# A share of c's products on GpSimd, six PSUM banks while no expert tiles run, and a reordered start

### Which function is being tuned?

```python
def _L0_xattn_ref(k, v, q, ssm_kernel, D, head_dim):
    ...
    kv = jnp.einsum('bhil,bhjl->bijhl', k_, v_)
    ...
    out = y + kv * D[None, None, None, :, None]      # y: kv convolved with the kernel
    out = jnp.einsum('bijhl,bhil->bjhl', out, q_)
    ...
def _L0_ffn_ref(hidden_states, router_w, Wa, Wb):
    ...
    rw, selected_experts = jax.lax.top_k(routing_weights, TOP_K)
    ...
    for e in range(N_EXPERTS):
        out = out + combine[:, e, None] * (x @ Wa[e] @ Wb[e])
    ...
x = x + _L0_xattn_ref(ctx_2048, ctx_2048, _layernorm(x, axis=-1), L0_xattn_ssm_kernel, L0_xattn_D, 8)
x = x + _L0_ffn_ref(_layernorm(x, axis=-1), L0_ffn_router_w, L0_ffn_Wa, L0_ffn_Wb)
```

### What was edited?

Products of c: those with the third and the opposite channel are made by GpSimd, a head ahead, those with the first two stay with VectorE. The units of the first 19 stages (no tiles yet) go through six banks instead of three. In these stages VectorE makes the own products ahead of the second-half sums, weighs two more units ahead of these too, and looks up slots later; TensorE counts ranks behind unit 4 and takes unit 5 ahead of turning the last result. At the start the taps and skip terms come as one array by the first load, the Toeplitz matrix is loaded earlier, other loads later, GpSimd does one power on constants at once, fewer moments stand ahead of the first units, and the experts' weights are loaded over eight stages instead of four.

```diff
+FREE = NU * opens(0)
+ALL_BANKS = YB + 3
+def bank_of(no):
+    return no % ALL_BANKS if no < FREE else no % YB
...
+        unit_ps = [*y_ps, xg_ps, h_ps, o_ps]
...
             def load_c(h):
                 if h >= 2:
                     sp.wait_ge(s_prod, h - 1)
+                    sp.wait_ge(s_near, h - 1)
...
+            sp.dma_start(taps_mem[:, P:PAD + 1], taps).then_inc(s_taps, 16)
             load_x(0)
             sp.dma_start(cst[:, 0:K_UP], consts[:, 0:K_UP]).then_inc(s_first, 16)
             load_c_row(0)
             load_c(0)
+            sp.wait_ge(s_padd, 1)
+            sp.dma_start(padded, kp).then_inc(s_padw, 16)
             load_x(1)
+            sp.wait_ge(s_padw, 16)
+            load_toeplitz(0)
+            load_c_row(1)
             load_c(1)
...
             def weights(s):
-                n = s - 3
-                if 0 <= n < NB:
+                n, inner = divmod(s - 3, 2)
+                if 0 <= n < NB and inner == 0:
...
+            def products(h):
+                c, p = c_in[:, h % 2], pair[:, h % 2]
+                own = c[:, :, 0:CH]
+                pool.wait_ge(s_c[h % 2], 16 * (h // 2 + 1))
+                if h >= 2:
+                    pool.wait_ge(s_y, NU * (h - 1))
+                nc.gpsimd.tensor_tensor(p[:, :, 2 * CH:D0], own, c[:, :, 3 * B:3 * B + CH], ALU.mult)
+                nc.gpsimd.tensor_tensor(p[:, :, D4:REC], c[:, :, 0:CH // 2], c[:, :, CH // 2:CH], ALU.mult).then_inc(s_prod, 1)
...
             for s in range(END):
+                if 2 <= s + 1 < H:
+                    products(s + 1)
...
-            for h in range(1, 4):
-                moments1(h, 1)
+            moments1(1, 1)
             norm_q(1)
+            for h in range(2, 4):
+                moments1(h, 2)
...
             def convolve(h, u):
...
                     pe.wait_ge(s_prod, h + 1)
+                    pe.wait_ge(s_near, h + 1)
...
-                if no >= YB:
-                    pe.wait_ge(s_wt, no - YB + 1)
+                if bank_free(no):
+                    pe.wait_ge(s_wt, bank_free(no))
...
-            def products(h):
+            def near_products(h):
...
-                nc.vector.tensor_tensor(p[:, :, 0:D0].rearrange("p n (d c) -> p n d c", d=3), repeated(own), shifted(own, B), ALU.mult)
-                nc.vector.tensor_tensor(p[:, :, D4:REC], c[:, :, 0:CH // 2], c[:, :, CH // 2:CH], ALU.mult).then_inc(s_prod, 1)
+                ahead = bass.AP(own.tensor, own.offset + B, [own.ap[0], own.ap[1], [B, 2], [1, CH]])
+                nc.vector.tensor_tensor(p[:, :, 0:2 * CH].rearrange("p n (d c) -> p n d c", d=2), own.unsqueeze(2).to_broadcast([P, NB, 2, CH]), ahead,
+                                        ALU.mult).then_inc(s_near, 1)
...
-                if 1 <= s <= H:
+                if opens(0) <= s <= H:
                     sum_pairs(s - 1, 1)
                 if s + 1 < ALONE:
                     own_products(s + 1)
...
                     weigh(s, 2)
                     weigh(s, 3)
+                if 1 <= s < opens(0):
+                    sum_pairs(s - 1, 1)
...
```

More of the change, by code:

```diff
@@ L209, with bank_free, tile_bank_free, build @@
 BATCHES = {1: (4, 8)} | {4 * b - 3: (4 * b, 4 * b + 4) for b in range(2, NQ)}
+FREE = NU * opens(0)
+ALL_BANKS = YB + 3
+def bank_of(no):
+    return no % ALL_BANKS if no < FREE else no % YB
+def bank_free(no):
+    return max([i + 1 for i in range(max(0, no - 2 * ALL_BANKS), no) if bank_of(i) == bank_of(no)], default=0)
+def tile_bank_free(bank):
+    return max(i + 1 for i in range(FREE) if bank_of(i) == bank)
 def batch_count(h):
-    return 1 if h == 0 else 2 if h < 4 else 2 + h // 4
-def build(nc, x_t, x_turned, c_t, c_flat, taps, skip, w_r, w_a, w_b, consts, out_t):
+    return h + 1 if h < 2 else 3 if h < 4 else 3 + h // 4
+def build(nc, x_t, x_turned, c_t, c_flat, taps, w_r, w_a, w_b, consts, out_t):
     padded = nc.dram_tensor("padded_taps", [H, PAD], F32, kind="Internal").ap()
@@ L240, in build @@
         wr, wr_c = sb("wr", [P, NB, E]), sb("wr_centred", [P, NB, E])
-        skips = sb("skips", [H, 1])
         x = sb("x", [P, H, L])
@@ L251, in build @@
         strips = wt[:, :, 0:W0].rearrange("p n (d c) -> p n d c", d=3)
-        kp = wt[0:H].rearrange("p n c -> p (n c)")[:, 0:PAD]
+        taps_mem = wt[0:H].rearrange("p n c -> p (n c)")
+        kp, skips = taps_mem[:, 0:PAD], taps_mem[:, PAD:PAD + 1]
         x2t = sb("x2_turned", [P, NB, CH])
@@ L303, in build @@
         s_cr, s_cT, s_own, s_d0, s_prod = sem("c_row_loaded"), sem("c_less_sum"), sem("channel_sums"), sem("own_products"), sem("products")
+        s_near = sem("near_products")
         s_qn, s_qT, s_qev, s_qs = sem("q_normed"), sem("q_turned"), sem("q_evacuated"), sem("q_sums")
@@ L421, in _ @@
             load_c(0)
+            sp.wait_ge(s_padd, 1)
+            sp.dma_start(padded, kp).then_inc(s_padw, 16)
             load_x(1)
+            sp.wait_ge(s_padw, 16)
+            load_toeplitz(0)
+            load_c_row(1)
             load_c(1)
-            load_c_row(1)
             sp.dma_start(wr[:], w_r.rearrange("(c p) e -> p c e", p=P)).then_inc(s_wr, 16)
@@ L427, in _ @@
             load_x(2)
-            load_x(3)
-            sp.wait_ge(s_padw, 16)
             load_x_turned(0)
-            for h in range(4, 8):
+            for h in range(3, 8):
                 load_x(h)
             def weights(s):
-                n = s - 3
-                if 0 <= n < NB:
+                n, inner = divmod(s - 3, 2)
+                if 0 <= n < NB and inner == 0:
                     sp.dma_start(wa[:, :, n, :], w_a[:, n * P:(n + 1) * P, :].rearrange("e p n -> p e n")).then_inc(s_wa, 16)
+                elif 0 <= n < NB:
                     part = slice(2 * n, 2 * n + 2)
@@ L529, in fetch @@
                                                  bass.IndirectOffsetOnAxis(out_of[:, k, h:h + 1], 0)).then_inc(s_g[i], 16)
+            def products(h):
[6 more added lines that the diff above has]
+                nc.gpsimd.tensor_tensor(p[:, :, D4:REC], c[:, :, 0:CH // 2], c[:, :, CH // 2:CH], ALU.mult).then_inc(s_prod, 1)
             nc.gpsimd.memset(minus_half[:], -0.5).then_inc(s_set, 1)
             nc.gpsimd.memset(zeros[:], 0.0).then_inc(s_set, 1)
-            pool.wait_ge(s_set, 2)
+            nc.gpsimd.memset(rstd1[:, 0:1], 1.0).then_inc(s_set, 1)
+            pool.wait_ge(s_set, 3)
+            power(shift1[:, 0:1], rstd1[:, 0:1], s_set)
+            pool.wait_ge(s_set, 4)
             scale1(0, 1, 1)
-            scale1(1, 4, 2)
+            products(0)
+            scale1(1, 2, 2)
+            products(1)
+            scale1(2, 4, 3)
             for s in range(END):
+                if 2 <= s + 1 < H:
+                    products(s + 1)
                 if s % 2 and 0 <= (s - 3) // 2 < H // 2:
@@ L567, in moments1 @@
             def moments1(h, turned):
+                off = xn[:, h, :] if h < XR else junk[:]
                 act.wait_ge(s_x[h % 8], 16 * (h // 8 + 1))
-                if turned:
+                if h >= XR:
                     act.wait_ge(s_qT, turned)
@@ L574, in moments1 @@
                     act.wait_ge(s_dev1, h)
-                nc.scalar.activation(junk[:], x[:, h, :], ACT.Copy, accum_out=total1[:, h:h + 1]).then_inc(s_mo1, 1)
+                nc.scalar.activation(off, x[:, h, :], ACT.Copy, accum_out=total1[:, h:h + 1]).then_inc(s_mo1, 1)
                 act.wait_ge(s_mo1, 2 * h + 1)
@@ L578, in moments1 @@
                 act.wait_ge(s_mo1, 2 * h + 2)
-                nc.scalar.activation(junk[:], x[:, h, :], ACT.Square, bias=nmean1[:, h:h + 1], accum_out=dev1[:, h:h + 1])\
+                nc.scalar.activation(off, x[:, h, :], ACT.Square, bias=nmean1[:, h:h + 1], accum_out=dev1[:, h:h + 1])\
                     .then_inc(s_dev1, 1)
@@ L688, in evacuate @@
                         hidden_out(b)
[L690 to L693, removed]
             moments1(0, 0)
-            act.wait_ge(s_padw, 16)
-            act.dma_start(toep[:, 0, :], bass.AP(padded.tensor, 1, [[1, P], [1, L]])).then_inc(s_t[0], 16)
             norm_q(0)
             q_out(0)
-            for h in range(1, 4):
-                moments1(h, 1)
+            moments1(1, 1)
             norm_q(1)
+            for h in range(2, 4):
+                moments1(h, 2)
             for s in range(END):
@@ L771, in convolve @@
                     pe.wait_ge(s_prod, h + 1)
+                    pe.wait_ge(s_near, h + 1)
                     pe.wait_ge(s_d0, h + 1)
                 no = NU * h + u
-                if no >= YB:
-                    pe.wait_ge(s_wt, no - YB + 1)
+                if bank_free(no):
+                    pe.wait_ge(s_wt, bank_free(no))
                 lo, hi = UNITS[f]
                 for n in range(r + 1):
-                    product = pe.matmul(y_ps[no % YB][:, 0:hi - lo], toep[:, h % 2, (r - n) * P:(r - n + 1) * P],
+                    product = pe.matmul(unit_ps[bank_of(no)][:, 0:hi - lo], toep[:, h % 2, (r - n) * P:(r - n + 1) * P],
```

(60 more changed lines are left out.)

### Where does the old version spend its time?

The page is one execution under the profiler, slowest core; times in us unless marked ns, Lnnn a source line. Parts: engine busy times, 40 slices in busy tenths (PEclk is TensorE's granted clock), DMA queues, the critical chain, the costliest instruction groups (busy, mean ns, idle before and its releaser), DMA issues.

```text
span 709.8 us, 10972 instructions
## 1 busy us (share of the span) xinstructions
PE 640.9 (90%) x3260; PEld 481.7 (68%) x3260; DVE 540.5 (76%) x1078; ACT 337.6 (48%) x877; POOL 178.1 (25%) x184
## 2 busy tenths in 40 slices
PE   3988988888988898789999999999989999999994
PEld 2766766667767677567777778777767766775442
DVE  2799998999999999978888898889887433610147
ACT  4455443444534554255556566455534465564000
POOL 1000053017106303400160006000510077300660
PEclk9999999999999999899999999999999999999998
DMA  8347468226234523764465445444565389984783
GB/s 261 94 133 233 139 187 245 96 84 225 80 96 145 189 91 100 236 185 139 139 239 157 141 137 200 150 141 139 175 219 161 105 300 397 339 288 184 216 285 141
DMA packets 85736, 127.98 MB, mean 180 GB/s; under 512 B 8048, under 2 KB 40432, under 8 KB 85680
## 3 DMA queue, kind: packets, MB, share of 16 engines
q1 hardware_dynamic: 76432, 97.51, 43.2%
q0 software_dynamic: 8960, 29.37, 11.6%
q10 hardware_dynamic: 288, 0.41, 0.3%
HBM read 79.73 MB, written 47.53 MB: 179 GB/s over the span
## 4 chain that ended last, share of the span: by engine, by line
PE 60%; DVE 27%; DMA 6%; issue 5%; SPq 2%; ACT 1%; DVEq 0%; ACTq 0%
PE y L778 25%; PE h_ps L844 8%; PE o_ps L863 7%; DVE weighted L1087 4%; PE y L915 4%; PE y L888 4%; PE xg_ps L826 4%; DVE weighted L1084 4%; DVE pair L1046 2%; DVE qs L1053 2%; PE m_ps L802 2%; DVE weighted L1073 2%; DMA weighted<-in_x_turned_dram 2%; DVE weighted L1089 2%; DVE weighted L1070 2%
## 5 line engine op out<-in xcount | busy, mean ns | idle before, releaser
L778 PE MATMUL y<-pair,toep 128*128 128x320 f32 (+1 forms) x1280 | 345.0, 414 | 18.5 <-DVE weighted L1073 6.8
L778 PEld LDWEIGHTS y<-pair,toep 128*128 128x128 f32 x1280 | 234.1, 193 | 78.4 <-issue 15.8
L487 POOL TENSOR_TENSOR rstd<-ve,minus_half 128x2 f32<-128x2 f32 (+3 forms) x25 | 21.2, 848 | 369.1 <-DVE ve L1009 368.9
L844 PEld LDWEIGHTS h_ps<-wa,xg_turned 128*128 128x128 f32 x560 | 71.1, 193 | 35.3 <-issue 35.3
L1073 DVE TENSOR_TENSOR weighted<-y,qs 128x320 f32<-128x320 f32 x128 | 62.2, 486 | 27.4 <-PE y L778 25.3
L844 PE MATMUL h_ps<-wa,xg_turned 128*128 x560 | 77.1, 281 | 3.4 <-ACT hidden_turned L636 3.1
L512 POOL DMA_INDIRECT sorted_rows<-xn,slot_of x56 | 73.5, 1313 | 23.9 <-issue 14.9
L863 PE MATMUL o_ps<-wb,hidden_turned 128*128 x140 | 73.6, 608 | 0.8 <-ACT hidden_turned L636 0.8
L564 ACT COPY weighted<-weighted 128x288 f32<-128x288 f32 x64 | 28.3, 442 | 91.8 <-DVE weighted L1073 91.8
L1087 DVE TENSOR_TENSOR weighted<-weighted 128x768 f32<-128x768 f32 x64 | 61.3, 958 | 5.9 <-DMA weighted<-in_x_turned_dram 3.7
L1070 DVE TENSOR_TENSOR weighted<-y,qs 128x256 f32<-128x256 f32 x128 | 53.7, 419 | 12.2 <-PE y L778 11.4
(11 more groups left out here) (131 smaller groups left out, 876.5 us busy)
## 6 DMA issues: line engine op xcount, KB each, us to landing
xg<-sorted_rows SPq DMA_DIRECT2D x70, 256.0 KB, 3.6
outputs<-yo SPq DMA_DIRECT2D x70, 256.0 KB, 2.7
c_in<-in_c_t_dram SPq DMA_DIRECT2D x32, 352.0 KB, 4.9
x<-in_x_t_dram SPq DMA_DIRECT2D x32, 256.0 KB, 5.4
weighted<-in_x_turned_dram SPq DMA_DIRECT2D x32, 256.0 KB, 3.3
out_dram<-x SPq DMA_DIRECT2D x32, 256.0 KB, 2.9
toep<-padded_taps SPq DMA_DIRECT2D x31, 256.0 KB, 4.3
sorted_rows<-zeros SPq DMA_DIRECT2D x23, 256.0 KB, 3.9
```

The costliest lines, as they stand in the source:

```text
L778: product = pe.matmul(y_ps[no % YB][:, 0:hi - lo], toep[:, h % 2, (r - n) * P:(r - n + 1) * P], pair[:, h % 2, n, lo:hi], start=(n == 0), ...
L844: product = pe.matmul(h_ps[:, 0:RANK], xgt[:, n * P:(n + 1) * P], wa_flat[:, bass.ds(offsets[t] + n * RANK, RANK)], start=(n == 0), stop=( ...
```

### How long did it take before?

| | before |
|---|---|
| time, median of 3 | 711.07 us (710.93 to 711.49) |
| the profiled execution's own time | 711.64 us |
| its span | 709.8 us |
| TensorE (PE) busy | 640.9 us, 90% |
| VectorE (DVE) busy | 540.5 us, 76% |
| ScalarE (ACT) busy | 337.6 us, 48% |
| GpSimd (POOL) busy | 178.1 us, 25% |
| chain that ended last | PE 60%, DVE 27%, DMA 6%, issue 5% |

### What was expected?

VectorE was taken to bound the first nineteen heads, TensorE the rest. 12 us from 17 heads and about 3 us at the start made 15 us off 711: 696 us, range 685 to 707.

### Did it help?

The kernel now needs 2.5% more time.

The changed kernel takes 729.75 us (727.26 to 731.26), the kernel before 711.28 us in the same comparison: a ratio of 1.0251, interval 1.0216 to 1.0285. The change was forecast to bring 15 us and costs 18.5.

What follows compares the result with a forecast made beforehand.

Steps and rivals of the forecast that it cites:

- VectorE sets the pace of the first heads, and 1.0 us of it goes to GpSimd: First nineteen heads: VectorE works some 14.4 of about 15.0 us per head; moving products takes 1.0 us from it.
- the hold-up at 0.6 us per head: VectorE's sums of two SBUF operands may be held up while GpSimd reads the same memory: 0.6 us per head.
- The 12 us that were forecast from this: First heads: 1.0 us saved and 0.3 us idle recovered, against 0.6 us; 0.7 us net times 17 heads.
- After head 18 nothing is counted; once the tiles run, TensorE is the limit: Heads after 18, with expert tiles running: TensorE busy 98.70 of 100 us, so no gain or loss counted.
- Own products ahead of the sums and six banks attack TensorE's waits: Per ten heads: own products attack 12.8 us before turning q, six banks 4.4 us before the convolution.
- The start gives about 3 us: Kernel start: an earlier load of the first convolution matrix and fewer moments ahead give about 3 us.
- The other side: Rival: VectorE stands still throughout GpSimd's work, 1.0 us worse per head or 17 us, half repaid; slower over 0.2%: 0.08.

### Why was the prediction wrong?

**The main cause of the measured outcome.** GpSimd's products fall on VectorE's choosing of experts at three places behind head 19. There they hold up two 0.19 us steps, which take 1.21 and 0.65 us; the delay goes from the weighing of the head's last unit through ScalarE's copies to TensorE, which waits 2.30 us instead of 0.82 and then runs at 1.2 GHz instead of 2.4 for most of 7 us (about 3 us at one of the places). Three heads take 75.20 us instead of 63.28, 11.9 of the 18.5 us lost. With one wait added, which puts these products behind the choosing at the three places, they take 63.31 us and the kernel 717.73 us instead of 729.75. By medians that is 12.0 us; by the ratios to the kernel before, 1.0251 and 1.0109, it is 1.42% or 10 us.

**The second cause** is the new order in the first 19 stages. Ranks and slots later, and own products ahead of the second-half sums, leave TensorE one wait of 3.75 us behind a choosing and another of 1.94 us for the slots, where there were pieces of 1.01 and 1.53 us. With all products on VectorE the kernel took 1.0054 of the time of the kernel before in the new order (715.44 us) and 0.9939 in the old one (705.79): 1.15%, or 8.2 us. The clock falls behind the long wait (0.84 instead of 1.00 from 78 to 100 us), but that is the smaller part where it could be read: with matmuls on constants in TensorE's waits it stayed at 1.00 around one of these places, and the head still took 17.24 us, between 19.20 in the changed kernel and 13.90 before. Which of the moved pieces counts most was not tried.

The sum, from the ratios to the kernel before (two of the runs were on another chip, where that kernel took 710.03 us): 4.3 us off for the new start and six banks (0.9939), which were not tried apart; 8.2 for the order (1.0054); 3.9 for GpSimd's products without the collisions (1.0109), of which the intervals overlap (1.003 to 1.0079 and 1.006 to 1.0158); 10.1 for the collisions (1.0251). Together this is 17.9 us; by medians it is 18.5.

Point by point:

- *VectorE sets the pace of the first heads, and 1.0 us of it goes to GpSimd.* The saving was there: 0.95 us per head (1749 + 418 - 1217 ns). The step that sized the hold-up at 0.6 us per head, for which no row stood, failed: VectorE's busy time rose by 1.1 us in all instead of falling by 30, so it lost about 0.98 us per head by being held up. An ordinary head took 13.29 us with GpSimd's help and 13.20 without it. The 12 us that were forecast from this (0.7 us net for 17 heads, 0.3 of it recovered idle time) were none. The Trainium skill, "SBUF — State Buffer", section "Who interferes with whom", says that a VectorE instruction with two SBUF inputs contends with a GpSimd instruction that reads SBUF. This trace agrees: 1.38 us instead of 0.42 for such an instruction, and 0.48 as ever for one that reads PSUM.
- *After head 18 nothing is counted; once the tiles run, TensorE is the limit.* This is the step that failed most. A lighter VectorE was worth nothing there, but a VectorE that is late at one place isn't free: TensorE waits for it through ScalarE, and pays twice, by 1.5 us of delay and by its clock. With matmuls on constants put into these waits the clock stayed up, and 7.5 of the 11.9 us came back.
- *Own products ahead of the sums and six banks attack TensorE's waits.* The waits for the own products didn't shrink; from 76 to 300 us they came to 26.2 us in 11 times instead of 18.3 in 15. Fewer and longer waits took more than many short ones, in part by the clock. Six banks as such were right: three banks in the new order took 742.65 us instead of 729.75.
- *The start gives about 3 us.* Right: the q sums of head 1 came 4.2 us earlier (22.30 instead of 26.46).
- *The other side: GpSimd needs twice the time, and VectorE stands still for all of it, 720 us.* GpSimd's two operations need 1.28 and 0.91 us in the median, twice VectorE's 1.0 indeed, but VectorE lost about half of it, 0.98 us per head. So the time went the way of this rival, but not by its mechanism: VectorE lost next to nothing net per head, and most of the loss was made in three heads.

### What carries over to other kernels?

Work that moves from the engine at the limit to one that holds it up while it works is worth what it saves less what it stops; here 0.95 us saved and 0.98 us lost per head, and this sum must be made before the rest. Then ask on which of the other engine's steps the moved work falls: a start behind four small steps instead of among them decided 10 to 12 us. When an order is changed, look for the longest single wait that is left on TensorE and not only for the sum of its waits, read the granted clock behind it, and see what stands behind that wait in TensorE's list. To find such a loss, compare the time from stage to stage: here six of 32 heads, three early and three late, held nearly all of it.

### What did the runs show of the hardware?

- A GpSimd multiplication held up even the smallest VectorE steps: a 128x32 one of 192 ns took 1209 ns, and a 128x2 TENSOR_SCALAR, one SBUF operand and two constants, 0.94 us, while its mean was 158 ns before.
- GpSimd's multiplication of 128x512 took 1.28 us in the median, that of 128x256 0.91; the longest of 128x512, 2.31 us, started at 7.23 us beside a 1.23 us product of VectorE.
- Single waits of TensorE of 2.30 and 3.84 us were followed by a granted clock of 0.50 for 7 to 10 us, in which TensorE was nearly always busy; waits of 2.28 and 3.84 us at two other places by only about 3 us of it. Behind a wait of 2.43 us, with matmuls on constants in the longer wait ahead of it, the clock stayed at 1.00 at one place and fell at another (0.81 from 100 to 108 us). The waits of 0.82 and 1.53 us at the same places in other runs were followed by no low clock.
